# Square roots on ScalarE, the mean of empty rows added on VectorE, and earlier logits in a fused GNN kernel

### What does this kernel compute?

```python
agg = jnp.einsum('ij,jh,ijh->ih', adj, x, T)          # T: edge table, 512 x 512 x 128
gi = agg @ w_ih.T + b_ih;  gh = x @ w_hh.T + b_hh
r = sigmoid(ir + hr);  z = sigmoid(iz + hz);  n = tanh(in_ + r * hn)
x = layernorm(x + (1 - z) * n + z * x)                # eps 1e-5
h = jnp.einsum('ni,hid->hnd', x, W)
energy = leaky_relu(s_src[:, :, None] + s_dst[:, None, :], 0.2)   # s_*: h times a
energy = where(adj[None] > 0, energy, -9e15)
x = layernorm(x + softmax(energy) @ h)
```

### What was edited?

- The inverse deviation of the second pair's first normalisation and of the last normalisation is a square root on ScalarE and a reciprocal on VectorE, where both were an addition on VectorE and a power on GpSimd. The first pair keeps the old form. Dummy activations on one element (`ready`) stand ahead of the roots and of the exponential.
- The mean of h for empty rows was copied to one row and added by eight rank-one matmuls (`spread_mean`). It is now built in all 128 partitions and added to the residual by four operations on VectorE. Four narrow matmuls put the flags of the empty rows under the sums of the exponentials. The transposes of the flags on TensorE are gone.
- TensorE's order: `edge_logits(0)` comes ahead of the second pair's y transposes, a part of `gather_h(0, 2, ...)` and `add_mean(0)` come behind `edge_logits(1)`, the z transposes come ahead of `gather_h(1, 0, ...)`, and 20 more gather matmuls stand behind the transposes of the maxima.
- The last normalisation of the second pair's columns is done over all heads at once, where it was done in two halves.

```diff
+            def deviation(k):
+                ts = slice(2, 4) if k == 1 else slice(0, 4)
+                act.wait_ge(s_eps, 2)
+                act.wait_ge(s_var, k + 1)
+                nc.scalar.activation(spread[:, ts], mv[:, ts, 1], ACT.Sqrt, bias=eps_col[:, k - 1:k]).then_inc(s_std, 1)
+            def ready(func, k):
+                nc.scalar.activation(warm[:, k:k + 1], warm[:, 0:1], func)
...
-                act.wait_ge(s_erp, 1)
-                nc.scalar.copy(erow[:].rearrange("a q p -> a (q p)"), bank[7][0:1, :]).then_inc(s_er, 1)
+                act.wait_ge(s_emp, 1)
+                nc.scalar.copy(empty16[:], empty[:]).then_inc(s_emp16, 1)
                 scaled_h(0, h_parts[:, 0], s_h)
                 keep_agg(1)
                 gates(1)
+                ready(ACT.Sqrt, 2)
+                deviation(1)
                 scaled_h(1, h_parts[:, 0], s_h)
-                act.wait_ge(s_meanp, 1)
-                nc.scalar.copy(meanrow[:, 0:H], mean_bank).then_inc(s_mean, 1)
+                ready(ACT.Exp, 3)
                 act.wait_ge(s_zd, 1)
                 nc.scalar.activation(vals[:, :, H:HV], zd[:], ACT.Exp).then_inc(s_pe, 1)
+                ready(ACT.Sqrt, 4)
+                deviation(2)
...
                 gather_h(0, 1, (8, 9, 0, 1, 2, 3))
+                edge_logits(0)
                 raw_x1(1)
                 project(1)
                 pe.wait_ge(s_tz, 2)
                 gather_h(0, 0, range(4, 8))
                 gather_h(0, 1, range(4, 8))
                 pe.wait_ge(s_hlo, 1)
-                gather_h(0, 2, range(NC))
-                edge_logits(0)
+                gather_h(0, 2, (8, 9, 0, 1, 2, 3))
+                edge_logits(1)
+                gather_h(0, 2, range(4, 8))
                 add_mean(0)
-                edge_logits(1)
-                pe.wait_ge(s_h, 2)
-                gather_h(1, 0, range(NC))
                 pe.wait_ge(s_npre, 2)
                 pe.wait_ge(s_zs, 1)
...
                 mm.then_inc(s_zT, 1)
+                pe.wait_ge(s_h, 2)
+                gather_h(1, 0, range(NC))
                 pe.wait_ge(s_hres, 2)
-                gather_h(1, 1, range(NC))
-                pe.wait_ge(s_hlo, 2)
-                gather_h(1, 2, range(4)).then_inc(s_hg, 1)
-                gather_h(1, 2, (8, 9)).then_inc(s_hg, 1)
+                gather_h(1, 1, (0, 1, 2, 3, 8, 9))
                 pe.wait_ge(s_zm, 1)
...
-                gather_h(1, 2, range(4, 8)).then_inc(s_hg, 1)
+                gather_h(1, 1, range(4, 8))
+                pe.wait_ge(s_hlo, 2)
+                for chunks in (range(4), (8, 9), range(4, 8)):
+                    gather_h(1, 2, chunks).then_inc(s_hg, 1)
                 add_mean(1).then_inc(s_meanp, 1)
...
+                for t in range(Q):
+                    nc.tensor.matmul(num_bank[t // 2][:, t % 2, H:HV], ident16[:], empty16[:, t:t + 1].broadcast_to([P, NH]),
+                                     start=(t % 2 == 0), stop=False, skip_group_check=True)
...
-                spread_mean(0)
...
-                spread_mean(1)
...
+            def invert(k):
+                ts = slice(2, 4) if k == 1 else slice(0, 4)
+                dve.wait_ge(s_std, k)
+                nc.vector.reciprocal(rstd[:, ts], spread[:, ts]).then_inc(s_rstd, 1)
...
+                for q in range(Q):
+                    own = x1n[:].rearrange("p n (q d) -> p n q d", q=Q)[:, :, q]
+                    ins = nc.vector.scalar_tensor_tensor(own, mean_bank.rearrange("p (n d) -> p n d", n=NH), empty[:, q:q + 1],
+                                                         own, ALU.mult, ALU.add)
+                link(ins)
                 link(reciprocals(0))
                 link(divide(0, slice(0, NH)))
-                dve.wait_ge(s_x1n, 16 * Q)
                 link(residual(slice(0, 2), slice(0, NH)))
-                reciprocals(1).then_inc(s_rcp, 1)
                 final_stats((0,), slice(0, NH))
-                dve.wait_ge(s_rcp, 1)
-                for k in range(2):
-                    ns = slice(2 * k, 2 * k + 2)
-                    link(divide(1, ns))
-                    link(residual(slice(2, 4), ns))
-                    link(final_stats((1,), ns))
-                    final_var(ns, link)
+                link(reciprocals(1))
+                link(divide(1, slice(0, NH)))
+                link(residual(slice(2, 4), slice(0, NH)))
+                link(final_stats((1,), slice(0, NH)))
                 finish()
```

More of the change, by code:

```diff
@@ L76, in build_gnn @@
         row_w = sb("row_w", [P, Q * 20], F16)
-        warm = sb("warm", [1, 1])
+        warm = sb("warm", [1, 8])
         prefix = sb("prefix", [P, Q, N], F16)
@@ L97, in build_gnn @@
         empty = sb("empty", [P, Q])
-        erow = sb("erow", [1, Q, P])
+        empty16 = sb("empty16", [P, Q], F16)
         a_bd = sb("a_bd", [P, 2, NH])
@@ L120, in build_gnn @@
         x1n = sb("x1n", [P, Q, H])
-        part512 = sb("part512", [P, 1], BF16)
-        meanrow = sb("meanrow", [1, HV])
+        part512 = sb("part512", [P, P], BF16)
+        eps_col = sb("eps_col", [P, 2])
+        spread = sb("spread", [P, Q])
         u_parts = sb("u_parts", [P, Q, 2 * NH, 3])
@@ L128, in build_gnn @@
         z_sb = sb("z_sb", [P, NC, NH])
-        z2 = sb("z2", [P, 8 * NH])
+        z_all = sb("z_all", [P, NC * NH])
         zs = sb("zs", [P, 2, 2, NH])
@@ L181, in build_gnn @@
         zT_bank = bank[2][0:16, :]
-        mean_bank = bank[5][0:1, 0:H]
+        mean_bank = bank[5][:, 0:H]
         num_bank = [bank[k][:, 0:2 * HV].rearrange("p (t f) -> p t f", t=2) for k in (2, 3)]
@@ L244, in build_gnn @@
         s_ihT = sem("s_ihT"); s_abd = sem("s_abd"); s_wap = sem("s_wap"); s_wa = sem("s_wa")
-        s_sq = sem("s_sq"); s_totp = sem("s_totp"); s_flag = sem("s_flag"); s_emp = sem("s_emp"); s_erp = sem("s_erp")
-        s_er = sem("s_er"); s_rrp = sem("s_rrp"); s_rr = sem("s_rr"); s_new = sem("s_new")
+        s_sq = sem("s_sq"); s_totp = sem("s_totp"); s_flag = sem("s_flag"); s_emp = sem("s_emp"); s_emp16 = sem("s_emp16")
+        s_rrp = sem("s_rrp"); s_rr = sem("s_rr"); s_new = sem("s_new")
         s_xg = sem("s_xg"); s_xgc = sem("s_xgc"); s_ep = sem("s_ep"); s_agg = sem("s_agg"); s_aggT = sem("s_aggT")
@@ L352, in _ @@
                         nc.gpsimd.tensor_copy(acol[:, par].unsqueeze(3), src).then_inc(s_acol, 1)
[L353 to L356, removed]
-            for k in range(2):
-                pool.wait_ge(s_var, 3 + k)
-                nc.gpsimd.tensor_tensor(rstd[:, 2 * k:2 * k + 2], epsv[:, 2 * k:2 * k + 2], mhalf[:, 0:2], ALU.pow)\
-                    .then_inc(s_rstd, 1)
+            pool.wait_ge(s_var, 1)
+            nc.gpsimd.tensor_tensor(rstd[:, 0:2], epsv[:, 0:2], mhalf[:, 0:2], ALU.pow).then_inc(s_rstd, 1)
         @block.scalar
@@ L367, in _ @@
             act.wait_ge(s_pad, 1)
-            nc.scalar.activation(warm[:], warm[:], ACT.Tanh)
+            nc.scalar.activation(warm[:, 1:2], warm[:, 0:1], ACT.Tanh)
             act.wait_ge(s_x, 16)
@@ L463, in _ @@
                     gates(g)
+                    if g == 1:
+                        deviation(1)
                     scaled_h(g, h_sb, s_hc)
@@ L688, in _ @@
                 project(0)
[L689 to L693, removed]
                 aggregate(1)
@@ L736, in _ @@
                 pe.wait_ge(s_h, 1)
-                pe.wait_ge(s_er, 1)
+                pe.wait_ge(s_rr, 1)
                 gather_h(0, 0, (8, 9))
@@ L757, in _ @@
                 for k in range(2):
-                    nc.tensor.transpose(zT_bank[:, (1 + k) * P:(2 + k) * P], z2[:, 16 * k:16 * k + 16], ident[:])
+                    nc.tensor.transpose(zT_bank[:, (1 + k) * P:(2 + k) * P], z_all[:, 16 * k:16 * k + 16], ident[:])
                 for k in (0, 3):
@@ L771, in _, with scatter @@
                     at = (2 * P + 64, 0)[hf]
-                    mm = nc.tensor.matmul(z_bank[64 * hf:64 * hf + 64, 32:48], zmax[:, at:at + 64], ident[0:16, 0:16],
+                    own = ident[0:16, 0:16].rearrange("r (g k n) -> r g k n", g=2, k=2)[:, :, hf]
+                    mm = nc.tensor.matmul(z_bank[64 * hf:64 * hf + 64, 32:40], zmax[:, at:at + 64], own,
                                           start=True, stop=True)
                 mm.then_inc(s_mT, 1)
-                gather_h(1, 2, range(4, 8)).then_inc(s_hg, 1)
+                gather_h(1, 1, range(4, 8))
+                pe.wait_ge(s_hlo, 2)
+                for chunks in (range(4), (8, 9), range(4, 8)):
+                    gather_h(1, 2, chunks).then_inc(s_hg, 1)
                 add_mean(1).then_inc(s_meanp, 1)
-                def scatter(c, t, first=False):
+                def scatter(c, t):
                     return nc.tensor.matmul(num_bank[t // 2][:, t % 2], rT_at(c, t), vals[:, c],
[L780 to L787, removed]
+                                            start=False, stop=False, skip_group_check=True)
+                pe.wait_ge(s_emp16, 1)
+                for t in range(Q):
```

(62 more changed lines are left out.)

2 lines of the change are left out of this document (1 added, 1 removed).

### Where does the old version spend its time?

One profiled execution on the slowest core, in us unless ns is written; L12 is line 12 of the kernel. 1 busy time (PEld: TensorE's weight loads), 2 busy tenths in 40 slices (PEclk: granted clock), 3 DMA queues, 4 the chain that ended last, 5 costly groups with the idle time before them and its releaser, 6 DMA issues.

```text
span 70.9 us, 1473 instructions
## 1 busy us (share of the span) xinstructions
PE 46.0 (65%) x545; PEld 38.4 (54%) x545; DVE 44.4 (63%) x160; ACT 16.9 (24%) x39; POOL 16.8 (24%) x30
## 2 busy tenths in 40 slices
PE   0001677285699869199998993949999857980000
PEld 0000774074499764048987682839999736860000
DVE  4557999979975774221044987685559647339950
ACT  0800334808202100322258535520300020000000
POOL 2910028237908568100000050001200000000430
PEclk9999999999999999999999999999999999999855
DMA  0758931101120202200000000000000330000022
GB/s 0 195 106 298 349 54 35 39 0 37 42 46 0 53 21 62 49 0 0 9 0 0 0 0 0 9 0 0 0 9 0 75 73 5 0 9 9 5 69 79
DMA packets 4617, 3.08 MB, mean 43 GB/s; under 512 B 2016, under 2 KB 3808, under 8 KB 4608
## 3 DMA queue, kind: packets, MB, share of 16 engines
q1 hardware_dynamic: 3488, 2.30, 11.2%
q0 software_dynamic: 320, 0.66, 4.0%
q10 hardware_dynamic: 800, 0.00, 0.6%
HBM read 2.43 MB, written 0.26 MB: 38 GB/s over the span
## 4 chain that ended last, share of the span: by engine, by line
PE 34%; DVE 33%; another core or an unknown queue 9%; ACT 5%; DMA 5%; issue 5%; POOL 2%; POOLq 1%; DVEq 1%; ACTq 0%
PE bank L532 7%; DVE prefix L900 7%; PE bank L723 5%; DMA adj_i<-in_adj 5%; PE bank L779 5%; DVE colhot L934 4%; DVE posm L918 3%; PE bank L785 2%; PE bank L559 2%; PE bank L552 2%; PE bank L707 2%; DVE eprod L1079 1%; ACT g_r L407 1%; POOL rstd L355 1%
## 5 line engine op out<-in xcount | busy, mean ns | idle before, releaser
L340 POOL DMA_INDIRECT edge<-in_L_gnn_edge_table,eidx x10 | 11.2, 1122 | 13.6 <-DVE eidx L942 11.8
L532 PE MATMUL bank<-x,colhot 128*128 128x128 bf16 x120 | 9.2, 237 | 0.3 <-ACT xr L382 0.3
L532 PEld LDWEIGHTS bank<-x,colhot 128*128 128x128 f16 x120 | 8.2, 108 | 1.5 <-issue 1.2
L723 PE MATMUL bank<-h_parts,colhot 128*128 128x128 bf16 x120 | 7.6, 218 | 0.0
L723 PEld LDWEIGHTS bank<-h_parts,colhot 128*128 128x128 f16 x120 | 7.1, 96 | 0.2
L500 PE MATMUL bank<-rowhot,posm 128*128 128x128 f16 (+1 forms) x48 | 4.7, 264 | 3.0 <-DVE rowhot L923 3.0
L355 POOL TENSOR_TENSOR rstd<-epsv,mhalf 128x2 f32<-128x2 f32 x2 | 1.7, 829 | 19.7 <-DVE epsv L1031 19.7
L1079 DVE TENSOR_TENSOR eprod<-edge,xr 128x128 f32<-128x128 f32 x10 | 2.5, 288 | 5.5 <-ACT xr L382 4.6
L900 DVE TENSOR_TENSOR_SCAN prefix<-ones_adj,adj_i 128x512 f16<-128x512 f16 x4 | 4.9, 1219 | 1.3 <-DMA adj_i<-in_adj 1.3
L500 PEld LDWEIGHTS bank<-rowhot,posm 128*128 128x128 f16 x48 | 3.7, 131 | 3.5 <-DVE posm L918 1.8
L934 DVE TENSOR_TENSOR colhot<-bank,slot 128x512 f16<-128x512 f32 x8 | 5.1, 678 | 0.9 <-PE bank L500 0.9
(11 more groups left out here) (169 smaller groups left out, 96.3 us busy)
## 6 DMA issues: line engine op xcount, KB each, us to landing
adj_i<-in_adj SPq DMA_DIRECT2D x4, 256.0 KB, 5.0
x_il<-in_x SPq DMA_DIRECT2D x1, 256.0 KB, 5.6
x1n<-x SPq DMA_DIRECT2D x4, 64.0 KB, 2.1
out<-out_sb SPq DMA_DIRECT2D x2, 128.0 KB, 1.8
whh_sb<-in_L_gnn_w_hh SPq DMA_DIRECT2D x1, 192.0 KB, 6.3
wih_sb<-in_L_gnn_w_ih SPq DMA_DIRECT2D x1, 192.0 KB, 6.0
edge<-in_L_gnn_edge_table,eidx POOLq DMA_INDIRECT x10, 2.8
wcat<-in_L_gnn_W SPq DMA_DIRECT2D x1, 64.0 KB, 6.0
```

The costliest lines, as they stand in the source:

```text
L340: nc.gpsimd.indirect_dma_start(out=edge[:, c], out_offset=None, in_=edge_table, in_offset=bass.IndirectOffsetOnAxis(ap=eidx[:, c:c + 1], a ...
L532: nc.tensor.matmul(x_bank[k % 2][:, i * P:(i + 1) * P], cols_at(jb, c), x3[:, s, jb], start=(jb == 0 and s == 0), stop=(jb == Q - 1 and s ...
L723: mm = nc.tensor.matmul(hg_at(c), cols_at(jb, c), h3[:, s, jb], start=(g == 0 and s == 0 and c % 4 == 0 and jb == 0), stop=False, skip_gro ...
```

### How long did it take before?

| | before |
|---|---|
| median of 3 runs | 72.94 us (72.91 to 76.1) |
| profiled execution, its own time | 72.62 us |
| its span | 70.9 us |
| busy: PE / DVE / ACT / POOL | 65% / 63% / 24% / 24% |
| 44 to 53 us: PE / DVE / ACT busy | 7.98 / 5.71 / 2.08 us of 9 |
| 53 to 57 us: PE / DVE busy | 3.73 / 3.16 us of 4 |
| 57 to 64 us: PE / DVE busy | 5.34 / 3.18 us of 7 |
| 64 to 70.9 us: PE / DVE / POOL busy | 0 / 4.01 / 1.41 us of 6.9 |
| granted TensorE clock over the span | 0.972 |

### What was expected?

TensorE's queue was taken to bound the stretch until the logits are summed, then VectorE's scans, TensorE again, then a VectorE chain. -1.2 - 0.1 - 1.3 - 0.5 = -3.1 us gave 69.9 us, range 69.1 to 71.0.

### Faster or slower?

New time over old: 0.9536, so faster.

| | before | after |
|---|---|---|
| median | 74.09 us (10 runs, 72.67 to 77.48); 72.94 in the 3 runs shown ahead | 69.45 us (10 runs, 69.02 to 70.05) |
| ratio of the times | | 0.9536, 95% interval 0.9495 to 0.9578 |
| span of the profiled execution | 70.9 us | 67.3 us |
| busy: PE / DVE / ACT / POOL | 65 / 63 / 24 / 24% | 66 / 66 / 32 / 22% |

The median of 74.09 us holds some disturbed executions; the ratio, which leaves such runs out, is the comparison.

The account below looks back on a forecast made before the run.

Parts of the forecast that it names:

- First term: From the second pair's y transposes to the scans: z reduction at about 51.4 instead of 52.55 us, scans following, -1.2 us.
- Second term: From the scans to the first scatter: exponential not queued behind the copied mean, but 28 gathers and mean remain, about -0.1 us.
- Third term: In the scatter: eight rank-one matmuls leave, 2 x 0.64 = -1.3 us; four VectorE multiply-adds fall in waiting time.
- Fourth term: In the tail: half-sized passes merge, root and reciprocal replace the 0.72 us power, against earlier first-half statistics; about -0.5 us.
- Table loads counted as 0: On ScalarE: three function table changes at 1.28 us each, asked for by dummy activations while it idles, cost 0.
- The rival that I named: On ScalarE: three table loads not hidden, 3 x 1.28 = 3.8 us, about 73.7 us; no chance of its own given.

### Why was the prediction right?

The forecast was 69.9 us, 3.1 us faster, from four terms; the kernel took 69.45 us, ratio 0.9536 (0.9495 to 0.9578).

The main cause is that the mean of the empty rows left TensorE and ScalarE's path. With the mean alone put back as eight rank-one matmuls (the copied mean behind the exponential, so not in its way) the kernel took 71.12 us, and the stretch from the y transposes to the last output was 1.31 us longer than its 17.18. Besides, in the kernel before ScalarE copied the mean at 57.73 us and only then, at 57.90, began the exponential, whose inputs were ready at 57.18: 0.72 us lost. The rows of the kernel before:

```profile
56.85 0.33 DVE L1144 TENSOR_TENSOR zd<-zs,bank 64x8 f32<-64x8 f32 x2
...
57.73 0.26 ACT L449 COPY meanrow<-bank 1x128 f32<-1x128 f32 x1 [6.74 <-PE bank L732]
57.90 0.23 ACT L451 ACTIVATE vals<-zd 128x40 f32<-128x40 f32 x1
58.16 1.62 DVE L1152 TENSOR_TENSOR vals<-bank,vals 128x512 f32<-128x512 f32 x3 [0.98 <-ACT vals L451]
```

With the changed roots and mean but the old order of TensorE's queue the exponential began 0.04 us behind its inputs, 0.68 us less. Together, an estimate from these traces, that is 2.0 of the 3.69 us; the copy was not put back alone. The order of the queue (whole order back: 0.53 us longer) and the first root (power back: 0.41 us longer) come behind it. The last root and the merged tail were not tried alone. The change also holds a shorter way to form the logits and their differences to the maxima, which the diff ahead leaves out: the exponential's inputs take 0.26 us after it (55.39 to 55.65) and took 0.44 us (56.74 to 57.18). It had no term in the forecast, and in the changed kernel it brings little, since the products wait for the gathers there.

- **First term: z sums and scans 1.2 us earlier.** Right. The forecast had the first pair's logits fit in TensorE's idle time of 1.02 us ahead of the y transposes, which is down to 0.38 us. The first scan starts 5.25 us behind the y transposes instead of 6.46, 1.21 us less. TensorE's queue set that time before and VectorE's splits set it now: with the old order in the changed kernel the z reduction went back from 3.69 to 4.62 us, and with the power in place of the root the u parts and the z reduction came 0.39 us later and the end 0.41 us. The root saved 0.39 us where I had taken 0.5.
- **Second term: from the scans to the scatter, -0.1 us.** Nearly: 4.70 to 4.47 us, -0.23. Two things hide in this small number. The exponential no longer waits for the mean's copy, and the gathers that the new order leaves behind the transposed maxima take most of it back: the products wait 0.77 us behind the start of the exponential, and 0.27 us with the old order. So the order's 1.03 us at the scans (6.28 to 5.25) is worth only 0.53 us at the end.
- **Third term: eight rank-one matmuls leave the scatter, -1.3 us.** The matmuls were on the path, as said, but the size of the saving on TensorE was off and not all of it reached the end. TensorE's scatter fell from 4.65 to 2.95 us, -1.70. I subtracted the matmuls' own 2 x 0.64 us; but the 24 scatter matmuls took 1.17 + 1.10 + 1.11 = 3.38 us in three groups between them and take 2.95 us in one run. With the rank-one matmuls back it was 4.66 us. VectorE, and not TensorE, sets the second reciprocal in the changed kernel: from the first scatter matmul to this reciprocal it took 4.75 us and takes 3.51, -1.24. That this, and the 1.31 us of the kernel with the matmuls back, lie so near the forecast 1.3 is luck: a saving 0.4 us larger than counted, less some 0.5 us that VectorE could not follow. That the four adds on VectorE cost nothing was right: without them VectorE waited 0.97 us and reached the first reciprocal 0.09 us earlier.
- **Fourth term: the tail, -0.5 us.** The forecast had the merged passes and the root against VectorE's first-half statistics, which now come ahead of the second reciprocal. From TensorE's last scatter to the last output it fell from 5.06 to 4.51 us, as forecast; behind the second reciprocal alone it fell from 4.96 to 3.95 us, -1.01, but 0.46 us of that has only moved ahead of the reciprocal. From the last moments to the first output that needs them it takes 0.63 us with root and reciprocal (63.05 to 63.68) and took 1.04 us with addition and power (66.98 to 68.02).
- **Table loads counted as 0.** Right, because the dummies ask for the roots' loads in time: without the dummies the kernel took 72.56 us, nearly the 72.9 of before, and the stretch was 2.55 us longer. The rival that I named, 3.8 us for three loads on the path, would have been two loads, 2.55 us: the exponential's runs ahead of its wait by itself. The Trainium skill, ScalarE: Activation LUTs, What ACT_TABLE_LOAD costs, gives 1283 ns for a load. The traces have 1.28 us each time. The skill's section adds a drain of 1380 ns, 2.66 us for a switch. In the kernel without the dummies the root starts 1.30 us behind the start of its load (49.92 to 51.22 us), so that part does not appear, and the measurement decides.
- **The sum.** -1.21 - 0.23 - 1.70 - 0.55 = -3.69 us, -0.14 us ahead of the transposes, and 0.23 us more at the store, which I had not counted: -3.6 us of span. The forecast was -3.1; the difference is mostly the third term's 0.4 us. The median of 72.94 us less 3.1 is 69.84, which the forecast rounded to 69.9.

### What carries over to other kernels?

The eight small matmuls in the middle of a run of others cost TensorE more than their own time (1.70 us, where they measure 1.28 us), so work of rank one is worth moving to an engine that waits anyway; look in the trace for the idle time that will hold it (1.12 us of adds cost 0.09 us here). Then ask which engine sets the end once the work is gone: of TensorE's 1.70 us, 1.3 us arrived. Changing ScalarE's function table inside a chain of waits was free where a dummy activation asked for it while the engine idled; without the dummies it cost 1.28 us at each of two places and nothing at the third. An engine's work that is only moved behind the next wait can become that wait: ask which of the two arrives last at each join, as the 1.03 us that the new order of TensorE's queue won at the scans were 0.53 us at the end here.

### What did the runs show of the hardware that was not expected?

- A table load asked for by an activation does not always wait with it. In the kernel without the dummies the exponential's load ran at 52.73 us, 5.2 us ahead of the activation, the roots' loads only once the moments were there (49.92 and 65.37 us). In the program the roots have two waits (on the epsilons and on the moments), the exponential one; whether that is the reason was not tried. The Trainium skill, ScalarE: Activation LUTs, Step-by-step: what each stage is for, says that the compiler places the load right before its activation. The trace agrees that nothing stands between them on ScalarE, but the load is not bound to the activation's wait.
- The granted clock fell from 1.00 to 0.50 (2.4 to 1.2 GHz) behind an idle time of 0.91 us on TensorE when the first pair's logits stood late, and 32 gathers took 3.37 instead of 1.98 us; by 57 us the clock was at 1.00 again. The length of one idle time does not decide: without the dummies TensorE idled 1.40 us ahead of the second pair's logits, and the clock between 50 and 64 us stayed at 1.00. The first is a single profiled execution; what tells the two apart stays open. The longer idle time, in the kernel without the dummies:

```profile
52.48 0.41 PE L711 MATMUL bank<-u_parts,colhot 128*128 128x12 bf16 x10 [1.40 <-DVE u_parts L1092]
```

- The 24 scatter matmuls (fp32, 132 columns) take 0.123 us each in one run and 0.141 us each in groups of eight with rank-one matmuls between them. Whether the one-row weight loads cause it was not tried.
